# A gated recurrent-attention layer on one core: the up bias and zero rows in full-height matmuls, the state products of all heads in one piece, and new engine orders

## The chip, the cores and the metric

The kernel runs on 1 core of one Trainium2 chip. The metric is the device time of one launch in microseconds (us), lower is better. Five engines work side by side, each in its own program order: TensorE (PE, with its weight loads listed as PEld), VectorE (DVE), ScalarE (ACT), GpSimd (POOL) and SyncE (SP), which issues nearly all DMAs.

## What is computed

There are 8 batches of 256 tokens with 256 features. Each batch goes through a recurrent cell in attention form (8 heads of 32 features), then through a second block (attention of 16 heads over the heads of the same token, then a softly gated mixture of 8 experts), each with a residual.

```python
# first block, per batch: q = layernorm(x), k = v = ctx
cs = cumsum(log_sigmoid(fg)); log_D = cs_s - cs_t + ig_t        # masked to t <= s
C  = (q k^T / sqrt(32)) * exp(log_D - max(log_D))
h  = C v / (max(|sum C|, exp(-max)) + 1e-6)
x1 = x + tanh(g_xattn) * layernorm(h) * ln_scale
# second block, per token
h  = rmsnorm(layernorm(x1)) * gamma1
q  = h @ Wq + bq
kv = (h @ Wdown + bdown) @ Wup + bup                            # 64 -> 512
att = softmax(q k^T / 4) over the 16 heads of the token; out = att @ v
x2 = ln(x1) + out @ Wo + bo
h2 = rmsnorm(x2) * gamma2; gate = softmax(h2 @ Wg + bg)         # 8 experts
x  = x1 + tanh(g_ffn) * (x2 + sum_e gate_e * (h2 @ We_e))
```

## The kernel before

Every engine runs a hand-written list of pieces. `program(head, order, tail)` first yields a head list of (piece, batch), then goes through rounds s = 0, 1, ...: for each (piece, lag) of the order it yields the piece for batch s - lag, if that batch exists and was not in the head. So a software pipeline stands in five tables, `PE_ORDER`, `ACT_ORDER`, `DVE_ORDER`, `POOL_ORDER`, `SP_ORDER`, with their heads. Each engine takes its pieces strictly in order, and semaphores join them.

In one full round TensorE does, for up to four batches at different stages:

- X0 to X7 (lines 1391 to 1408, through `split_mm`, lines 1151 to 1155): the experts. Each is six matmuls of 128x512 (three products of high and low parts, two halves of the contraction) into one of two PSUM banks, `bank_x0` and `bank_x1`. VectorE adds each into `acc` with two instructions (pieces E0 to E7, line 1133).
- arg0, arg1 (lines 1272 to 1289): for a pair of heads the argument of the cell's exponential, as a bf16 product over 27 rows (`a_rows`, `m_rows`) and the mask (`ident_bf` times `mask4`, 128 rows). ScalarE takes the exponential (exp0, exp1).
- qk0, qk1 (line 1299): the cell's scores, 32 rows each; VectorE multiplies them with the exponential (score0, score1).
- state (line 1269): keys times values of the first 128 tokens, 128x132 per half, into `bank_o`; VectorE masks it to its diagonal blocks (mask, line 1033).
- pv0, pv1 (lines 1306 to 1319): for a pair of heads eight products of `cell` with `vals` (128x33 each, line 1313) and two products of the queries with `state` (128x66 each, line 1316), all into `bank_o`. ScalarE evicts in two instructions (pv_out0, pv_out1, lines 820 to 826); GpSimd scales and adds the state part (off, lines 649 to 657).
- hT, down, q, kv (lines 1231 to 1263): transposes of the normed x1, then Wdown, Wq and Wup. `down` gives 128 rows that hold its 64 results twice. `dt_hi` (ScalarE) and `dt_lo` (VectorE, lower 64 rows, the rounding remainder) make the f32r tile `dt`; kv multiplies it with `wu_hi` (128 rows) and its first 64 rows with `wu_lo`. Biases of q and up come from `bias_mm`: 3 rows of ones (`ones3`) times three bf16 parts of the bias (`bias3`), line 1160.
- sc_a, sc_b, pt_a, pt_b, val_a, val_b (lines 1320 to 1345): scores over heads, transposed softmax numerators, values. They need `q_grp` and `kv_all`, which SP regroups through DRAM (pieces qkv, lines 510 to 526); results go through DRAM again (o) before oT.
- oT, wo, h2T, gate, lgT: the output projection, the transposed h2, and the gate logits.

```python
pe.matmul(bank[:, :], dt[:, tk], wu_hi[:, :], start=True, stop=False, ...)
pe.matmul(bank[:, :], dt[0:L, tk], wu_lo[:, :], start=False, stop=False, ...)
bias_mm(bank[:, :], "up").then_inc(kv_done, 1)
```

That is the body of kv for one half of the tokens. The PSUM banks w0, w1, w2 are shared by many pieces; `fill(bank, sem, value)` makes a piece wait until the previous user of its bank has been read.

At the start of the run, before the rounds are full, stand the loads, the normalisation and transposition of all x and ctx, the gate rows (row_abs, row_scan, row_m on VectorE, row_a on GpSimd), the preparation of the weights (weights on ScalarE, w_lo on GpSimd), of the expert weights (we_hi, we_lo) and, in VectorE's piece bias, the split of the biases and the clearing of `kv_all`, `pt_hi`, `pt_lo`.

## Time and profile before

| | |
|---|---|
| time of 2 runs, median | 437.48 us (437.37 to 437.58) |
| the profiled execution, its own time | 437.48 us |
| its span, first to last instruction | 435.7 us |
| time outside the span | 1.8 us |
| granted TensorE clock, mean over the span | 0.867 of 2.4 GHz |
| busy: PE, DVE, ACT, POOL | 81%, 68%, 28%, 29% |

Matmuls overlap each other, so that their busy time is not their cost; the distance between the starts of two matmuls is. A row of the timeline gives start, duration, engine, line, operation, output<-inputs, shape and count, and in brackets the engine's idle time before it and what ended that. A granted clock of 1.00 is 2.4 GHz, 0.50 is 1.2 GHz.

### The profile page before, as it was taken

The numbers are of one execution on the slowest core, as the hardware profiler recorded it, in microseconds if no ns is written. First come the engines' busy times: TensorE is split into PE (matmuls) and PEld (weight loads), VectorE is DVE, ScalarE is ACT, GpSimd is POOL, SyncE is SP. The second block draws the span as 40 slices with busy tenths as digits, with TensorE's granted clock in tenths as the row PEclk, the third lists the DMA queues.
The fourth block names the chain that finished last, engine by engine and source line by source line (L and its number), as shares of the span: only waits on it lengthen the run. The fifth ranks groups of instructions, "written<-read, shape, count | busy, mean of one in ns | idle before, by whom it ended". The sixth has DMA issues, their size and how long they took to land.

```text
span 435.7 us, 8589 instructions
## 1 busy us (share of the span) xinstructions
PE 352.5 (81%) x3278; PEld 277.8 (64%) x3292; DVE 296.3 (68%) x663; ACT 120.2 (28%) x253; POOL 124.4 (29%) x197
## 2 busy tenths in 40 slices
PE   0356954985688799989989998999899978976866
...
GB/s 126 296 83 24 189 42 69 26 108 38 26 51 127 68 22 117 83 29 49 135 63 50 51 132 40 56 92 99 2 69 129 46 26 32 145 22 47 26 24 24
DMA packets 138345, 31.43 MB, mean 72 GB/s; under 512 B 120497, under 2 KB 136113, under 8 KB 138305
## 3 DMA queue, kind: packets, MB, share of 16 engines
...
## 4 chain that ended last, share of the span: by engine, by line
PE 63%; DVE 19%; issue 6%; POOL 4%; DMA 4%; ACT 2%; SPq 1%; POOLq 0%; DVEq 0%; ACTq 0%
PE w L1178 9%; PE bank_o L1313 7%; PE bank_x L1153 6%; PE bank_x L1154 6%; PE bank_x L1155 5%; PE bank_m L1299 4%; PE w L1153 4%; PE w L1155 3%; PE w L1154 3%; PE w L1167 2%; PE bank_o L1316 2%; PE w L1160 2%; DVE fbs L874 2%; PE w L1335 2%; DMA x_all<-in_x 2%
## 5 line engine op out<-in xcount | busy, mean ns | idle before, releaser
L1133 DVE SCALAR_TENSOR_TENSOR work<-bank_x,gate,work 128x256 f32<-128x256 f32 x128 | 61.1, 478 | 38.4 <-PE bank_x L1155 34.5
L1153 PE MATMUL bank_x<-we_hi,h_hi 128*128 128x512 f32 x128 | 59.7, 466 | 3.1 <-DVE work L1133 2.9
L707 POOL TENSOR_TENSOR gpw<-gmv 128x2 f32<-128x2 f32 x8 | 2.0, 246 | 189.3 <-DVE gmv L878 189.3
L1154 PE MATMUL bank_x<-we_lo,h_hi 128*128 128x512 f32 x128 | 54.0, 422 | 0.0
L1155 PE MATMUL bank_x<-we_hi,h_lo 128*128 128x512 f32 x128 | 53.2, 416 | 0.0
L1313 PEld LDWEIGHTS bank_o<-vals,cell 128*128 128x128 f32 x256 | 33.9, 211 | 4.2 <-issue 2.0
L1313 PE MATMUL bank_o<-vals,cell 128*128 128x33 f32 x256 | 34.4, 293 | 1.4 <-DVE cell L1044 1.4
L1153 PEld LDWEIGHTS bank_x<-we_hi,h_hi 128*128 128x128 f32 x128 | 27.1, 212 | 11.7 <-DVE work L1133 5.1
L1155 PEld LDWEIGHTS bank_x<-we_hi,h_lo 128*128 128x128 f32 x128 | 26.4, 206 | 6.4
L1154 PEld LDWEIGHTS bank_x<-we_lo,h_hi 128*128 128x128 f32 x128 | 27.2, 213 | 4.0
L1178 PE MATMUL w<-kv_all,pt_hi 128*32 128x128 f16 x512 | 23.2, 295 | 2.2 <-DVE pt_lo L1065 2.2
L1044 DVE SCALAR_TENSOR_TENSOR cell<-bank_m,decay 128x512 f32<-128x512 f32 x16 | 11.0, 687 | 19.9 <-PE bank_s L1299 19.5
L823 ACT ACTIVATE hm<-bank_o 128x264 f32<-128x264 f32 x16 | 6.3, 392 | 65.9 <-PE bank_o L1316 65.9
L1178 PE MATMUL w<-kv_all,q_grp 128*32 128x128 f16 (+1 forms) x768 | 23.9, 296 | 0.6 <-ACT en_t L773 0.6
L1299 PE MATMUL bank_m<-qt_all,ct_all 32*128 32x128 f32 x128 | 23.1, 331 | 1.2 <-ACT decay L816 1.2
L1167 PE MATMUL w<-ident,work 128*128 128x128 f32 x96 | 16.6, 301 | 8.2 <-DMA work<-o_dram 4.2
L1178 PEld LDWEIGHTS w<-kv_all,q_grp 128*32 128x32 f16 (+1 forms) x768 | 21.5, 115 | 2.4 <-issue 1.7
L1299 PE MATMUL bank_s<-qt_all,ct_all 32*128 32x128 f32 x128 | 23.1, 331 | 0.0
L1299 PEld LDWEIGHTS bank_m<-qt_all,ct_all 32*128 32x128 f32 x128 | 19.5, 229 | 5.3 <-issue 3.6
L1178 PE MATMUL w<-kv_all,pt_lo 128*16 128x128 f16 x256 | 20.6, 297 | 0.0
L1167 PEld LDWEIGHTS w<-ident,work 128*128 128x128 f32 x96 | 12.6, 155 | 12.0 <-DMA work<-o_dram 4.6
L1299 PEld LDWEIGHTS bank_s<-qt_all,ct_all 32*128 32x128 f32 x128 | 19.5, 229 | 0.0
...
## 6 DMA issues: line engine op xcount, KB each, us to landing
...
work<-in_x SPq DMA_DIRECT2D x8, 256.0 KB, 2.8
q_dram<-q_nat SPq DMA_DIRECT2D x8, 256.0 KB, 2.2
q_grp<-q_dram SPq DMA_DIRECT2D x8, 256.0 KB, 6.5
...
```

Of the source, the lines that this page charges most:

```text
L874: ins = dve.bn_stats(bn[:, j, :], src[:, j, :])
L1044: dve.scalar_tensor_tensor(out=cell[:, i, :], in0=bank_pair[i][:, :], scalar=QSCALE, in1=decay[:, i, :], op0=ALU.mult, op1=ALU.mult)\
L1133: dve.scalar_tensor_tensor(out=acc[:, j, :], in0=bank_x[k % 2][:, u * D:(u + 1) * D], scalar=gate[:, j, ex:ex + 1], in1=(base if ex == 0 e ...
L1153: pe.matmul(dst, a_hi, b_hi, start=start, stop=False, skip_group_check=True)
L1154: pe.matmul(dst, a_hi, b_lo, start=False, stop=False, skip_group_check=True)
L1155: return pe.matmul(dst, a_lo, b_hi, start=False, stop=stop, skip_group_check=True)
L1160: return pe.matmul(dst, ones3[:, :], bias3[:, off:off + size], start=False, stop=True, skip_group_check=True)
L1167: ins = pe.transpose(bank[:, c * S + j * P:c * S + (j + 1) * P], src[:, j, c * P:(c + 1) * P], ident[:, :])
L1178: ins = pe.matmul(bank[32 * j:32 * j + m, cols], x(4 * a + i, j, m), y[8 * j + 4 * a + i], start=(i == 0 and n == 0), stop=(i == 3 and n = ...
L1299: ins = pe.matmul(bank_pair[i][:, n * P:(n + 1) * P], ct_all[rows, c, cols], qt_all[rows, c, cols], start=(n == 0), stop=(n == NC * NJ - 1 ...
L1313: pe.matmul(bank_o[:, (2 * n + i) * VW:(2 * n + i + 1) * VW], cell[:, i, n * P:(n + 1) * P], vals_v[b % 2][:, j, c, 2 * p + i, :], start=T ...
L1316: ins = pe.matmul(bank_o[:, (8 + 2 * c) * VW:(10 + 2 * c) * VW], qt_all[:, c, b * S + P:(b + 1) * S], state[:, c, 2 * p:2 * p + 2, :].rear ...
```

## The change

Line numbers of the changed kernel are higher by 9 to 20.

1. **The up bias.** `wu_lo` gets 128 rows instead of 64. Rows 64 to 66 hold the three parts of the bias, the others zero. A new tile `dt_ones` holds the first 64 rows of `dt` and ones in its other 64; ScalarE writes it with one more 64x256 instruction in dt_hi. kv is then two matmuls per half instead of three. At the start, VectorE clears the new rows, makes `up_part` (one more copy), SP brings it in three small DMAs to rows of `kv_nat`, and ScalarE copies it once into `wu_lo`.
2. **Zero rows.** `a_rows`, `m_rows` and `bias3`, `ones3` get 128 rows; the added rows of `m_rows` and `bias3` are zero, and the arg pieces and q's bias multiply over all 128.
3. **The state products.** The two 128x66 products leave pv0 and pv1. A new piece past makes two products of 128x132 into `bank_o` for all heads, between pv0 and pv1; ScalarE evicts them in a new piece past_out, and pv_out0, pv_out1 are one instruction each.
4. **Orders.** All tables are new. The pipeline is as deep as before (in a round the same batches meet), but pieces move within it.

```diff
-PE_ORDER = [("hT", 3), ("X1", 5), ("arg1", 2), ("down", 3), ("q", 3), ("kv", 3), ("pv0", 2), ("X2", 5), ("X3", 5),
+PE_ORDER = [("X3", 4), ("oT", 3), ("X4", 4), ("past", 1), ("wo", 3), ("pv1", 1), ("X5", 4), ("X6", 4), ("X7", 4),
...
-        ones3 = sb("ones3", [3, P], BF16)
+        ones3 = sb("ones3", [P, P], BF16)
...
-        wu_lo = sb("wu_lo", [L, 2 * D], F32R)
+        wu_lo = sb("wu_lo", [P, 2 * D], F32R)
...
-        bias3 = sb("bias3", [3, NB], BF16)
+        bias3 = sb("bias3", [P, D], BF16)
...
-        m_rows = sb("m_rows", [32, NH, S], BF16)
-        a_rows = sb("a_rows", [32, S], BF16)
+        m_rows = sb("m_rows", [P, NH, S], BF16)
+        a_rows = sb("a_rows", [P, S], BF16)
...
+        dt_ones = sb("dt_ones", [P, S], F32R)
...
                 if piece == "off":
+                    pool.wait_ge(off_evict, b + 1)
                     pool.wait_ge(o_evict, 2 * (b + 1))
...
                 if piece == "dt_hi":
                     act.wait_ge(dn, b + 1)
                     wait(act, kv_done, NJ * b)
-                    act.activation(dt[:, :], w1[:, 0:S], ACT.Identity, bias=bd_col[:, 0:1]).then_inc(dn_hi, 1)
+                    if b == 0:
+                        act.wait_ge(bload, 16 * 6)
+                        act.activation(wu_lo[L:L + 3, :], up_rows, ACT.Copy)
+                    act.activation(dt[:, :], w1[:, 0:S], ACT.Identity, bias=bd_col[:, 0:1])
+                    act.activation(dt_ones[0:L, :], w1[0:L, 0:S], ACT.Identity, bias=bd_col[0:L, 0:1]).then_inc(dn_hi, 1)
...
-                    half = bank_o[:, 0:6 * 2 * VW].rearrange("p (k c x) -> p k c x", k=3, c=NC)
+                    half = bank_o[:, 0:4 * 2 * VW].rearrange("p (k c x) -> p k c x", k=2, c=NC)
                     act.activation(hm_v[:, :, :, 2 * p:2 * p + 2, :].rearrange("p j c k e -> p j c (k e)"),
-                                   half[:, 0:2], ACT.Copy)
-                    act.activation(off[:, :, 2 * p:2 * p + 2, :].rearrange("p c k e -> p c (k e)"),
-                                   half[:, 2], ACT.Copy).then_inc(o_evict, 1)
+                                   half, ACT.Copy).then_inc(o_evict, 1)
+                if piece == "past_out":
+                    act.wait_ge(past_done, b + 1)
+                    wait(act, cell_done, b)
+                    act.activation(off[:, :, :, :].rearrange("p c k e -> p (c k e)"), bank_o[:, 0:NC * HH * VW], ACT.Copy)\
+                       .then_inc(off_evict, 1)
...
+                    dve.memset(wu_lo[L:P, :].bitcast(F32), 0.0)
+                    dve.memset(dt_ones[L:P, :].bitcast(F32), 1.0)
+                    dve.memset(bias3[:, :], 0.0)
...
-                        ins = bias_mm(dst, "q")
+                        ins = pe.matmul(dst, ones3[:, :], bias3[:, :], start=False, stop=True, skip_group_check=True)
...
-                        pe.matmul(bank[:, :], dt[0:L, tk], wu_lo[:, :], start=False, stop=False, skip_group_check=True)
-                        bias_mm(bank[:, :], "up").then_inc(kv_done, 1)
+                        pe.matmul(bank[:, :], dt_ones[:, tk], wu_lo[:, :], start=False, stop=True, skip_group_check=True)\
+                          .then_inc(kv_done, 1)
...
+                if piece == "past":
+                    pe.wait_ge(state_ready, b + 1)
+                    fill(bank_o, off_evict, b + 1)
+                    for c in range(NC):
+                        ins = pe.matmul(bank_o[:, c * HH * VW:(c + 1) * HH * VW], qt_all[:, c, b * S + P:(b + 1) * S],
+                                        state[:, c].rearrange("p k e -> p (k e)"), start=True, stop=True)
+                    ins.then_inc(past_done, 1)
...
                             pe.matmul(bank_pair[i][:, j * NC * P:(j + 1) * NC * P],
-                                      a_rows[0:SLOPE + 3, j * P:(j + 1) * P],
-                                      m_rows_v[0:SLOPE + 3, :, hh, j * P:(j + 1) * P], start=(j == 0), stop=False,
+                                      a_rows[:, j * P:(j + 1) * P],
+                                      m_rows_v[:, :, hh, j * P:(j + 1) * P], start=(j == 0), stop=False,
```

**TensorE, from q's second bias to X2.** In a full round of the kernel before, q ends with a bias product, then come kv, pv0 with its state products, and X2 (`w` are the banks w0 to w2):

```order
L1160 MATMUL w<-bias,ones 128x256
L1260 MATMUL w<-wu_hi,dt 128x512
L1261 MATMUL w<-wu_lo,dt 128x512
L1160 MATMUL w<-bias,ones 128x512
L1260 MATMUL w<-wu_hi,dt 128x512
L1261 MATMUL w<-wu_lo,dt 128x512
L1160 MATMUL w<-bias,ones 128x512
L1313 MATMUL bank_o<-vals,cell 128x33 x8
L1316 MATMUL bank_o<-state,qt_all 128x66 x2
L1153 MATMUL bank_x<-we_hi,h_hi 128x512
```

The same place in the changed kernel:

```order
L1262 MATMUL w<-bias,ones 128x256
L1270 MATMUL w<-wu_hi,dt 128x512
L1271 MATMUL w<-wu_lo,dt_ones 128x512
L1270 MATMUL w<-wu_hi,dt 128x512
L1271 MATMUL w<-wu_lo,dt_ones 128x512
L1331 MATMUL bank_o<-vals,cell 128x33 x8
L1168 MATMUL bank_x<-we_hi,h_hi 128x512
```

Two matmuls of kv and the two state products are gone from here; the latter stand as one piece between X4 and wo.

**TensorE, where a round turns.** Before, h2T (the first row) is followed by the gate logits, then by sc:

```order
L1167 MATMUL w<-ident,work 128x128 x4
L1153 MATMUL w<-h_hi,wg_hi 32x256
L1154 MATMUL w<-h_lo,wg_hi 32x256
L1155 MATMUL w<-h_hi,wg_lo 32x256
L1153 MATMUL w<-h_hi,wg_hi 32x256
L1154 MATMUL w<-h_lo,wg_hi 32x256
L1155 MATMUL w<-h_hi,wg_lo 32x256
L1178 MATMUL w<-kv_all,q_grp 32x128 x8
L1178 MATMUL w<-kv_all,q_grp 16x128 x4
```

In the changed kernel h2T is followed by the 16 rows of sc, of which the last stands first here; then the gate logits, arg0 and pt_a (L1348):

```order
L1187 MATMUL w<-kv_all,q_grp 16x128 x4
L1168 MATMUL w<-h_hi,wg_hi 32x256
L1169 MATMUL w<-h_lo,wg_hi 32x256
L1170 MATMUL w<-h_hi,wg_lo 32x256
L1168 MATMUL w<-h_hi,wg_hi 32x256
L1169 MATMUL w<-h_lo,wg_hi 32x256
L1170 MATMUL w<-h_hi,wg_lo 32x256
L1302 MATMUL bank_m<-m_rows,a_rows 128x256 x2
L1302 MATMUL bank_s<-m_rows,a_rows 128x256 x2
L1307 MATMUL bank_m<-mask,ident_bf 128x512
L1307 MATMUL bank_s<-mask,ident_bf 128x512
L1348 MATMUL w<-ident,work 128x128 x4
```

The gate moved behind sc, arg0 from between X6 and X7 to here, and X0, which stood between sc and pt_a, to behind val_b.

**VectorE, at the start of the run.** Between score1 of batch 0 and that batch's cell (L962) stand, in the kernel before, the rest of the piece bias, with the clearing of three tiles, and row_abs of the later batches:

```order
L1044 SCALAR_TENSOR_TENSOR cell<-bank_s,decay 128x512
L943 TENSOR_SCALAR lst_row<-work,tx_col 128x256
L948 CAST bias_part<-bias_nat 16x48
L949 TENSOR_TENSOR bias_tmp<-bias_nat,bias_part 16x48
L950 CAST bias_part<-bias_tmp 16x48
L951 TENSOR_TENSOR bias_tmp<-bias_tmp,bias_part 16x48
L952 CAST bias_part<-bias_tmp 16x48
L954 MEMSET kv_all 128x4096
L955 MEMSET pt_hi 128x512
L956 MEMSET pt_lo 128x512
L920 SCALAR_TENSOR_TENSOR work<-work 48x256
L962 SCALAR_TENSOR_TENSOR nrm<-hm 128x16
```

In the changed kernel:

```order
L970 MEMSET pt_hi 128x512
L971 MEMSET pt_lo 128x512
L928 TENSOR_SCALAR xn<-x_all,mv,rstd 128x256 x4
L1059 SCALAR_TENSOR_TENSOR cell<-bank_m,decay 128x512
L1059 SCALAR_TENSOR_TENSOR cell<-bank_s,decay 128x512
L1048 TENSOR_TENSOR state<-bank_o,block_mask 128x264
L1059 SCALAR_TENSOR_TENSOR cell<-bank_m,decay 128x512
L1059 SCALAR_TENSOR_TENSOR cell<-bank_s,decay 128x512
L977 SCALAR_TENSOR_TENSOR nrm<-hm 128x16
```

The piece bias went ahead of the last xn and of score0. On the same engine row_scan of the later batches went from ahead of batch 0's norm to behind its kv_lo, and on GpSimd we_lo went from beside batch 1's x1 and norm to behind its y.

## Rows read from the trace of the kernel before

**Rows 1.** The page's part 1: busy time, share of the span, instructions.
```profile
PE 352.5 (81%) x3278; PEld 277.8 (64%) x3292; DVE 296.3 (68%) x663; ACT 120.2 (28%) x253; POOL 124.4 (29%) x197
```

**Rows 2.** Windows: a full round; busy us (count) of PE PEld DVE ACT POOL, clock, DMA.
```profile
229.00:270.00 41.00, 38.83 (x404) 31.27 (x402) 31.86 (x74) 11.61 (x26) 10.56 (x18) 0.92 0.48 72
```

**Rows 3.** Timeline: kv of one round and the matmul behind it.
```profile
245.30 0.50 PE L1260 MATMUL w<-wu_hi,dt 128*128 128x512 f32 x1
...
245.72 0.18 PEld L1261 LDWEIGHTS w<-wu_lo,dt 64*128 64x128 f32 x1 [0.24 <-issue]
245.72 0.50 PE L1261 MATMUL w<-wu_lo,dt 64*128 64x512 f32 x1
...
246.16 0.39 PE L1160 MATMUL w<-bias,ones 3*128 3x512 bf16 x1
...
247.64 1.19 PE L1313 MATMUL bank_o<-vals,cell 128*128 128x33 f32 x9
```

**Rows 4.** Timeline: two neighbouring matmuls of an expert piece.
```profile
240.79 0.39 PE L1154 MATMUL bank_x<-we_lo,h_hi 128*128 128x512 f32 x1
...
241.03 0.40 PE L1155 MATMUL bank_x<-we_hi,h_lo 128*128 128x512 f32 x1
```

**Rows 5.** Timeline: the bf16 mask and the weight load of the f32 matmul behind it.
```profile
264.76 0.38 PE L1288 MATMUL bank_s<-mask,ident_bf 128*128 128x512 bf16 x1 [0.16 <-issue]
264.76 0.19 PEld L1153 LDWEIGHTS bank_x<-we_hi,h_hi 128*128 128x128 f32 x1
```

**Rows 6.** Timeline: state, and pv1's state products with the matmul behind them.
```profile
233.56 0.61 PE L1269 MATMUL bank_o<-vals,kw 128*128 128x132 f32 x4
...
261.98 0.64 PE L1316 MATMUL bank_o<-state,qt_all 128*128 128x66 f32 x4
262.43 0.48 PE L1153 MATMUL bank_x<-we_hi,h_hi 128*128 128x512 f32 x1
```

**Rows 7.** Timeline: h2T and the first gate matmul.
```profile
266.37 0.60 PE L1167 MATMUL w<-ident,work 128*128 128x128 f32 x4
268.82 0.31 PE L1153 MATMUL w<-h_hi,wg_hi 128*32 128x256 f32 x1 [1.85 <-DVE h_lo L1101]
```

**Rows 8.** Windows behind pv0, in pv1, and of sc; the clock is third from the end.
```profile
208.70:212.10 3.40, 3.40 (x11) 2.82 (x11) 0.00 (x0) 0.56 (x2) 0.00 (x0) 0.50 0.49 172
219.50:222.00 2.50, 2.50 (x23) 2.46 (x22) 1.90 (x6) 0.28 (x1) 1.22 (x4) 1.00 1.83 79
228.80:231.60 2.80, 2.80 (x96) 2.58 (x92) 2.59 (x8) 0.47 (x1) 0.44 (x3) 0.57 0.00 0
```

**Rows 9.** Timelines of DVE and ACT: h2_lo, max_a, the first exponential, hT_lo.
```profile
226.95 0.88 DVE L1101 SCALAR_TENSOR_TENSOR h_lo<-w,g_col,h_hi 128x256 fp32r<-128x256 f32 x2 [0.24 <-ACT h_hi L853]
...
230.62 0.66 DVE L1051 TENSOR_REDUCE smax<-w 128x32 f32<-128x512 f32 x1
...
232.04 0.63 ACT L830 ACTIVATE work<-work 128x512 f32<-128x512 f32 x1 [2.77 <-DVE work L1053]
...
241.08 0.87 DVE L1007 SCALAR_TENSOR_TENSOR ht_lo<-w,g_col,ht_hi 128x256 fp32r<-128x256 f32 x2
```

**Rows 10.** Timelines of DVE and POOL at the start of the run.
```profile
57.83 0.34 DVE L943 TENSOR_SCALAR lst_row<-work,tx_col 128x256 f32<-128x256 f32 x1
...
65.10 0.19 DVE L962 SCALAR_TENSOR_TENSOR nrm<-hm 128x16 f32<-128x16 f32 x1
...
104.45 5.12 DVE L989 SCALAR_TENSOR_TENSOR wo_raw<-work,frs 128x256 f32<-128x256 f32 x2 [0.68 <-DVE work L979]
...
104.55 4.75 POOL L635 TENSOR_TENSOR we_lo<-we_raw,we_hi 128x2048 fp32r<-128x2048 f32 x1 [0.18 <-POOL frs L669]
```

**Rows 11.** Timeline of SP, and the page's DMA groups (last: us to landing).
```profile
251.14 0.46 SPq L520 DMA_DIRECT2D kv_dram<-kv_nat  x1
...
258.34 0.49 SPq L526 DMA_DIRECT2D q_grp<-q_dram  x1
...
q_grp<-q_dram SPq DMA_DIRECT2D x8, 256.0 KB, 6.5
```

More of the change, by code:

```diff
@@ new lines @@
+ACT_TAIL = []
+DVE_ORDER = [("E1", 4), ("E2", 4), ("score1", 1), ("E3", 4), ("oT_lo", 3), ("E4", 4), ("x2", 3), ("base", 3),
+             ("E5", 4), ("cell", 1), ("E6", 4), ("h2_lo", 3), ("x1", 1), ("max_a", 2), ("max_b", 2), ("E7", 4),
+             ("norm", 1), ("pt_lo_a", 2), ("sum_a", 2), ("pt_lo_b", 2), ("sum_b", 2), ("o_a", 2), ("o_b", 2),
+             ("score0", 0), ("mask", 0), ("lg_max", 3), ("hT_lo", 1), ("gate", 3), ("dt_lo", 1), ("E0", 3),
+             ("q_lo", 1), ("kv_lo", 1)]
@@ new lines @@
+DVE_HEAD = [("start", 0), ("stat", 0), ("xn", 0), ("stat", 1), ("xn", 1), ("stat", 2), ("row_abs", 0), ("stat", 3),
+            ("row_scan", 0), ("xn", 2), ("row_m", 0), ("bias", 0), ("xn", 3), ("score0", 0), ("mask", 0),
+            ("score1", 0), ("cell", 0), ("x1", 0), ("norm", 0), ("score0", 1), ("mask", 1), ("row_abs", 1),
+            ("hT_lo", 0), ("dt_lo", 0), ("q_lo", 0), ("kv_lo", 0), ("row_scan", 1), ("score1", 1), ("row_m", 1)]
+DVE_TAIL = []
+POOL_ORDER = [("off", 1), ("rms", 3), ("rs_a", 1), ("keys", 0), ("en", 0), ("rs_b", 1), ("y", 1)]
@@ L60 @@
+SP_HEAD = [("start", 0), ("gates", 0), ("weights", 0), ("rows0", 0), ("we", 0), ("vals", 0), ("bias", 0), ("x", 0),
+           ("rows", 0), ("vals", 1), ("gates", 1)]
 SP_TAIL = []
-LAST_LAG = 5
+LAST_LAG = 4
 class Chain:
```

88 lines of the change are left out of this document (33 added, 55 removed), and 4 rows, old and new, of the table PE_HEAD.

## The prediction

> **What bounds the kernel now.** I read the page's busy shares first: TensorE is busy 81% of the span, VectorE 68%, the others under 30% [rows 1]. Then windows of one round. From batch 1 on the run repeats a round of 40.9 us: kv starts at 245.30 in this one, and the same piece comes every 40.9 us. In it TensorE is busy 38.8 of 41 us and VectorE 31.9, at a mean clock of 0.92 [rows 2]. So TensorE's own sequence bounds a full round, and what it costs is read from the distance between starts. Five rounds are full; ahead of them lie some 143 us in which batches 0 and 1 go through one long chain of waits, and behind them some 90 us in which the pipeline empties.
>
> Four things in the round cost more than their arithmetic. (1) An expert matmul of 512 columns starts 0.24 us after the last [rows 4], but in kv the weight load stands idle 0.24 us and starts only with its matmul, 0.42 us after the last [rows 3]. The neighbours there have 128, 64 and 3 rows. (2) After h2T TensorE idles 1.85 us until VectorE has made h2_lo [rows 7]. (3) The granted clock is 0.50 for 3.4 us behind pv0 [rows 8], and 0.57 over sc, behind the wait of (2). (4) Each pv piece ends with two small state products, 0.45 us (261.98 to 262.43) [rows 6].
>
> **The change part by part, for a full round.**
>
> kv took 247.64 - 245.30 = 2.34 us [rows 3]. It becomes four matmuls of 128 rows and one type. At the experts' pace that is 4 x 0.24 = 0.95 us: -1.4. The bounds: if only the two bias matmuls go (some 0.31 each by the starts in rows 3) it is -0.6.
>
> Is it the number of rows? The mask is bf16 with 128 rows, and behind it the weight load of a 128-row f32 matmul starts with the mask's start, not behind its end [rows 5]; so the type alone does not stop the load, and between L1260 and L1261 the type does not change, only the rows [rows 3]. I take the rows as the cause. The Trainium skill points both ways. "TensorEngine Tiling", section Key Properties, says that a change of tiling mode (the array cut into 64 or 32 rows) drains the engine. "TensorE: Matmul & The Clock Gate", section LDWEIGHTS, says that only columns count and the contraction's rows do not; by that alone, zero rows would give nothing and kv -0.6. The load's own duration agrees with the second (0.18 us for 64 rows), the distance between starts with the first.
>
> q's two bias products (3 rows) and the two arg pieces (27 rows, then 128) have eight such borders. A border costs 0.24 - 0.02 before an f32 load; a bf16 load is shorter. I take 0.1 each: -0.8, bounds 0 and -1.5.
>
> The state products: 2 x 0.45 go, and one piece of two 132-column products comes, which is what state has: 0.45 (233.56 to 234.01; its row is x4) [rows 6]. -0.45. ScalarE loses one eviction. What is added is two more hand-overs of `bank_o`: past waits for pv0's eviction, pv1 for past's. Between pv0 and past stand X2, qk1, X3, oT, X4 (over 5 us), between past and pv1 stands wo, 12 matmuls (1.4 us), against an eviction of some 0.4: hidden. Were the cover gone, 0.5 us a round.
>
> dt_ones: one more 64x256 instruction on ScalarE, at most 0.5 us, before dt_lo, beside q's 1.6 us of matmuls: hidden, but barely.
>
> The gate wait: sc_a needs neither h2_lo nor w0, so it fills 1.45 of the 1.85 us [rows 7]; sc_b uses w0 and waits for the rest. -1.45.
>
> The clock: of the two pv pieces of a round, pv1, which stands between dense expert matmuls, keeps 1.00, and the one behind kv is followed by 3.4 us at 0.50 [rows 8]. After the change kv is as dense as the experts. So I expect this phase to go: half of 3.4 us, -1.7, bounds 0 and -1.7. The slow phase over sc costs sc nothing (2.8 us for 96 matmuls, the same as val at full clock) and X0 behind it 0.5: -0.5.
>
> Sum so far: -1.4 - 0.8 - 0.45 - 1.45 - 1.7 - 0.5 = -6.3, a round of 34.6 us for TensorE alone. VectorE's 31.9 us fit, but only just, and this is where the stall goes that was removed. VectorE must do h2_lo, x1 and max_a before ScalarE's exponential can free pt_a: from 226.95 to 232.04 + 0.63, 5.7 us [rows 9]. h2_lo starts 1.0 us after h2T, so pt_a can start 6.7 us after h2T. TensorE has sc (2.9), the rest of the wait (0.4), gate (0.8) and arg0 (0.9) in front of it and is there after 5.0, since X0 no longer stands between. +1.7. Behind it pt_b and val_a wait for soft_b and for norm and pt_lo_a, +0.8, and at the round's end h2 waits for rms, which GpSimd now does behind off, +0.9 (off 1.5 us and rms 2.1 us after pv1, against X5 to X7, 4.2 us). hT_lo comes 15.0 us after h2_lo [rows 9] and now has mask and lg_max ahead, 0.8 more: 1.0 + 15.0 + 0.8 = 16.8 us after h2T, while TensorE reaches down at 17.3; no further wait. +3.4 less 0.3 for what these waits share: +3.1.
>
> Round: -6.3 + 3.1 = -3.2, 37.7 us. Five rounds: -16.
>
> **The start.** Between score1 of batch 0 and its cell VectorE does bias and memsets, 57.83 to 65.10, 7.3 us [rows 10], while the cell's input is there at 63. In the change these run some 16 us earlier, while VectorE would wait. gates 3 also leaves the way of pv1, and row_scan of the later batches (2.9 us) leaves that of norm. I work out hT of batch 0 5.7 us earlier. Then x1 of batch 1 took 5.12 us beside GpSimd's we_lo of 4.75 us, where the same instruction takes 0.88 [rows 10]; we_lo now comes later: -4.2. Not all of it stays, because oT of batch 0 then waits for pv0 and qk1 of batch 2 at half clock, and h2 for off and rms. I take -8, bounds -2 (kv's share alone) and -14.
>
> **The end.** In the last two rounds sc no longer stands behind the wait and the gate (2.6 us), X0 leaves the path of pt_a (1.0), and the last lgT comes ahead of X0 (1.1). The DMA round trip of kv (below) takes back 0.5. -4.
>
> Sum: -16 - 8 - 4 = -28 of the span of 435.7, so 407.7, and with the 1.8 us outside it 409.5. The profiled execution took 437.48, the median itself, so no further step. I say **410 us**.
>
> **Rivals.** (A) *The slow clock stays.* TensorE now idles some 3 us in pieces around pt_a, and transposes and small matmuls stand there; a slow phase behind pv0 may also remain. For it: the present slow phases follow such stretches. Against it: pv1. 1.7 us a round and some at the start: 410 + 10 = 420.
>
> (B) *Rows do not matter*, only type or bank; the sentence of the skill on rows would then hold. kv gives -0.6 instead of -1.4 and the borders nothing: 1.6 us x 8 batches = 13, 423. Rows 3 and 5 speak against it.
>
> (C) *VectorE is the bound.* Its instructions wait for each other's ends; if it needs 31.9 us plus some 15% in waits and the pieces fall badly, rounds take 40 and only the two ends gain: 437.5 - 5 - 8 - 4 = 421, or, if the start gains only 2, 427.
>
> (D) *Slower: the round trip of keys and values.* From the issue of kv_dram to the landing of q_grp pass 258.34 + 6.5 - 251.14 = 13.7 us [rows 11]. It landed 4.8 us before sc (258.34 + 6.5 = 264.8; sc follows the gate, 268.82 + 0.8 = 269.6 [rows 7]). In the change sc stands 2.6 us earlier in a shorter round, while kv stands behind a longer VectorE chain: I find it landing 1 us before sc. If it lands late, TensorE, in order, stands still with all its pieces, and the clock falls behind the wait. Rounds get longer than 40.9 only when it lands over 3.2 us late; at 8 us late, five rounds cost 4.8 each, +24, against the 12 that the ends gain: 437.5 + 24 - 12 = 449.5. What speaks against it is that SP now issues it ahead of rows.
>
> **How the numbers follow.** Forecast 0.62 (410, its own range 403 to 417), A 0.15, B 0.05, C 0.15, D 0.03. Low end: all bounds of the start (-14) and no loss to the clock, 403. High end: A with some of C, 424. The measurement of this kernel can tell about 2% from no change, that is below 428.7 or above 446.2. Under 428.7 lie the forecast, A, B and nearly all of C: 0.92; within 2%: 0.06; slower: 0.02.
>
> **What would show it.** In the profile after: starts in kv 0.24 us apart and weight loads ahead of them (else B); a round of 37 to 38.5 us between equal pieces; no wait before gate, but one of 1 to 2 us before pt_a on ScalarE's exponential; clock 1.00 behind pv0 (else A); hT of batch 0 near 70 us instead of 75.8, and x1 of batch 1 at 0.9 us. The forecast is wrong if rounds take over 40 us, or if TensorE waits before sc on q_grp.

## The result: 400 us, and the profile after

The changed kernel takes 399.8 us (median of 11 runs, 397.1 to 401.8), beside 439.2 us for the kernel before on the same chip: ratio 0.910, 95% interval 0.906 to 0.914. A second series gave 400.7 us beside 438.7: 0.914 (0.910 to 0.917). So it is faster, as forecast, but by some 39 us and not by 28, and the time lies below the range of 403 to 424. Ratios, here and below, leave out executions that ran over 1.5% above the fastest of their kernel; the medians in us take them in.

The page and windows of the changed kernel, to be read beside [rows 1, 2, 8] (page: share of the span; windows: stretch, its length, busy us (count) of PE, PEld, DVE, ACT, POOL, clock, DMA share, GB/s):

```profile
PE 316.9 (80%) x3230; PEld 258.1 (65%) x3244; DVE 279.6 (71%) x667; ACT 118.3 (30%) x254; POOL 123.8 (31%) x197
...
PEclk9995776858896999999999999999999989999889
```

```profile
199.00:236.00 37.00, 34.42 (x398) 28.82 (x392) 30.35 (x73) 11.04 (x26) 10.09 (x19) 1.00 0.58 80
219.00:223.00 4.00, 4.00 (x37) 3.46 (x37) 3.32 (x7) 2.22 (x5) 0.00 (x0) 1.00 0.42 143
```

A full round is 37.0 us instead of 40.9, TensorE is busy 34.4 us of it instead of 38.8 of 41, and the clock is 1.00 throughout, also behind pv0 (219 to 223), where [rows 8] has 0.50. kv, beside [rows 3] (timeline of the changed kernel: start, duration, engine, line, operation, output<-inputs):

```profile
217.90 0.50 PE L1270 MATMUL w<-wu_hi,dt 128*128 128x512 f32 x1
218.24 0.39 PE L1271 MATMUL w<-wu_lo,dt_ones 128*128 128x512 f32 x1
218.46 0.40 PE L1270 MATMUL w<-wu_hi,dt 128*128 128x512 f32 x1
218.70 0.39 PE L1271 MATMUL w<-wu_lo,dt_ones 128*128 128x512 f32 x1
...
217.90 0.19 PEld L1270 LDWEIGHTS w<-wu_hi,dt 128*128 128x128 f32 x1
218.00 0.19 PEld L1271 LDWEIGHTS w<-wu_lo,dt_ones 128*128 128x128 f32 x1
218.24 0.19 PEld L1270 LDWEIGHTS w<-wu_hi,dt 128*128 128x128 f32 x1
```

The starts are 0.22 to 0.34 us apart, the load of L1271 (218.00) no longer waits for its matmul's turn (218.24), and pv0 follows at 218.93: kv takes 1.03 us, not 2.34. The waits of TensorE in the same round, beside [rows 7] (the bracket: idle time ahead, and what ended it):

```profile
200.74 1.58 PE L1187 MATMUL w<-kv_all,q_grp 128*32 128x128 f16 x48 [0.43 <-DVE h_lo L1116]
205.49 0.66 PE L1348 MATMUL w<-ident,work 128*128 128x128 f32 x4 [1.46 <-ACT work L841]
235.18 0.66 PE L1176 MATMUL w<-ident,work 128*128 128x128 f32 x4 [0.58 <-ACT work L857]
```

Together they are 2.47 us, where the round before had 2.17 (the 1.85 of [rows 7] and twice 0.16 ahead of a mask). The wait ahead of the gate has not gone; it has moved to sc_b (0.43), pt_a (1.46) and h2T (0.58).

Where did the 40.4 us between the two spans come from? One mark per batch serves to cut the run: the first matmul of wo. The span is then a start (to wo of batch 0), five rounds (to wo of batch 5), and an end. The last columns give the mean granted clock of the two stretches.

| kernel | start | five rounds | end | clock, start | clock, rounds |
|---|---|---|---|---|---|
| before | 133.5 | 205.7 | 96.5 | 0.76 | 0.89 |
| changed | 115.0 | 186.0 | 94.3 | 0.81 | 0.98 |
| difference (forecast) | -18.5 (-8) | -19.7 (-16) | -2.2 (-4) | | |
| s_data | 123.1 | 188.3 | 96.0 | 0.81 | 0.94 |
| s_order | 122.7 | 214.9 | 95.6 | 0.79 | 0.88 |

The last two rows belong to experiments below. The profiled execution of the changed kernel is one of its two fastest (397.2 us); that of the second series (span 398.8) has 117.0, 186.0 and 95.8. So the rounds repeat exactly, and start and end vary by some 2 us each: the start gained 16.5 to 18.5 us, the end 0.7 to 2.2. Both say where I was off: mostly in the start.

### The profile page after: what moved, and what is told of

The parts are those of the page before. It is cut to its first block, busy times and chain, and to the rows that moved or that the text cites. A ratio compares the mean times of both kernels' runs of the same rounds, so it can differ in the third digit from the quotient of the medians.

```text
span 395.3 us, 8522 instructions
## 1 busy us (share of the span) xinstructions
PE 316.9 (80%) x3230; PEld 258.1 (65%) x3244; DVE 279.6 (71%) x667; ACT 118.3 (30%) x254; POOL 123.8 (31%) x197
## 4 chain that ended last, share of the span: by engine, by line
PE 51%; DVE 16%; ACT 9%; DMA 8%; POOL 6%; issue 5%; SPq 3%; another core or an unknown queue 1%; DVEq 0%; POOLq 0%; ACTq 0%
PE bank_o L1331 7%; PE w L1187 7%; PE bank_x L1168 5%; PE bank_x L1170 4%; PE bank_x L1169 4%; PE w L1176 4%; PE bank_m L1318 4%; PE w L1348 3%; PE w L1168 2%; DMA o_dram<-work 2%; PE w L1169 2%; PE w L1170 2%; DVE fbs L885 2%; DMA x_all<-in_x 2%; DMA q_grp<-q_dram 2%
## 5 line engine op out<-in xcount | busy, mean ns | idle before, releaser
L1168 PE MATMUL bank_x<-we_hi,h_hi 128*128 128x512 f32 x128 | 55.2, 432 | 3.0 <-DVE work L1148 3.0
L1169 PE MATMUL bank_x<-we_lo,h_hi 128*128 128x512 f32 x128 | 51.3, 401 | 0.0
L657 POOL TENSOR_TENSOR off<-off,wg_b 128x264 f32<-128x264 f32 x8 | 5.8, 723 | 122.7 <-ACT hm L831 122.7
L1169 PEld LDWEIGHTS bank_x<-we_lo,h_hi 128*128 128x128 f32 x128 | 24.8, 194 | 3.5
L1176 PE MATMUL w<-ident,work 128*128 128x128 f32 x96 | 16.4, 297 | 13.3 <-ACT work L857 8.1
L1176 PEld LDWEIGHTS w<-ident,work 128*128 128x128 f32 x96 | 11.8, 149 | 19.0 <-ACT work L857 11.1
L1348 PE MATMUL w<-ident,work 128*128 128x128 f32 x64 | 11.7, 311 | 13.7 <-ACT work L841 13.7
L841 ACT ACTIVATE work<-work 128x512 f32<-128x512 f32 x16 | 10.0, 624 | 41.3 <-DVE work L1068 41.3
L1318 PE MATMUL bank_m<-qt_all,ct_all 32*128 32x128 f32 x128 | 20.2, 301 | 2.4 <-ACT decay L824 2.4
L1318 PEld LDWEIGHTS bank_m<-qt_all,ct_all 32*128 32x128 f32 x128 | 16.8, 201 | 6.0 <-ACT decay L824 3.9
L1318 PE MATMUL bank_s<-qt_all,ct_all 32*128 32x128 f32 x128 | 20.2, 302 | 0.0
L1348 PEld LDWEIGHTS w<-ident,work 128*128 128x128 f32 x64 | 7.4, 152 | 18.6 <-ACT work L841 17.8
```

Of the source, the lines that this page charges most:

```text
L657: pool.tensor_tensor(off_v, off_v, wg_b[:, 1, :].unsqueeze(2).to_broadcast([P, NH, VW]), ALU.mult)\
L841: act.activation(prob[:, a, :], prob[:, a, :], ACT.Exp, scale=HSCALE).then_inc(e_ready, 1)
L1168: pe.matmul(dst, a_hi, b_hi, start=start, stop=False, skip_group_check=True)
L1169: pe.matmul(dst, a_hi, b_lo, start=False, stop=False, skip_group_check=True)
L1176: ins = pe.transpose(bank[:, c * S + j * P:c * S + (j + 1) * P], src[:, j, c * P:(c + 1) * P], ident[:, :])
L1318: ins = pe.matmul(bank_pair[i][:, n * P:(n + 1) * P], ct_all[rows, c, cols], qt_all[rows, c, cols], start=(n == 0), stop=(n == NC * NJ - 1 ...
```

## Experiments

My theory was that full-height matmuls save TensorE's time and keep its clock, and that the orders then turn waits around with little net gain. The rival was that the orders hold the gain. Ratios are to the kernel before on the same chip; "start" and "rounds" are cut as in the table.

**The two halves of the change.** s_data is the kernel before, with its own orders and its state products per pair, plus the zero rows and the up bias in the low up weights:

> The kernel before with its own orders, with the zero rows (arguments, q bias) and the up bias in the low up weights alone; state products per pair as before. Theory 1 (the rows are worth what TensorE saves, and the clock behind pv0 follows): kv from 2.34 to about 1.0 us, the borders about -0.6 and the slow phase behind pv0 gone (-1.7) in each round, so rounds of 40.9 fall to 37.5-38.5 and the time to 414 +-4. Theory 2 (the rows save TensorE time, but other waits of the old order take it back): rounds stay above 39.8, time 428 or more, and the gain of the change lies in its orders.

Measured: 411.4 us, ratio 0.936 (0.931 to 0.941). Full rounds 37.3 to 37.6, as theory 1 had it.

s_kv is the same without the zero rows in arguments and q bias:

```diff
-  ins = pe.matmul(dst, ones3[:, :], bias3[:, :], ...)
+  ins = pe.matmul(dst, ones3[0:3, :], bias3[0:3, :], ...)
-  a_rows[:, j * P:(j + 1) * P], m_rows_v[:, :, hh, j * P:(j + 1) * P]
+  a_rows[0:SLOPE + 3, j * P:(j + 1) * P], m_rows_v[0:SLOPE + 3, :, hh, j * P:(j + 1) * P]
```

> The kernel before, own orders, with the up bias in the low up weights alone; arguments and q bias keep 27 and 3 rows. Of the 3.4 us a round that zero rows and up bias saved together, the borders in arguments and q were 0.75 in the changed kernel. Theory 1: kv's 1.3 us and the slow phase behind pv0 come from kv alone: rounds 38.2, time 417. Rival: the slow phase needs both to go: rounds 39.5 or more, time 425 or more.

Measured: 414.9 us, ratio 0.948 (0.942 to 0.953). Rounds 37.8 to 38.1 instead of 40.9: -3.0 for kv alone. The stretch behind pv0 (windows of s_kv):

```profile
198.50:203.00 4.50, 4.50 (x28) 3.92 (x28) 2.65 (x5) 0.57 (x3) 0.00 (x0) 1.00 0.39 130
```

So the 3.0 us are kv's own 1.3 and the 1.7 of the slow phase behind pv0, the two sizes that I had taken. h_xn, below, gives the 1.7 a second time: its rounds hold the same pieces as the kernel before, and two of them (from kv at 203.2 and at 284.8), with no slow phase behind pv0, take 39.2 us instead of 40.9. So the short matmuls of kv do not bring the slow phase every time.

s_order is the reverse: the changed kernel with 27-row arguments, a 3-row q bias and kv with a 64-row low product and a 3-row bias:

```diff
-  pe.matmul(bank[:, :], dt_ones[:, tk], wu_lo[:, :], start=False, stop=True, ...)
+  pe.matmul(bank[:, :], dt[0:L, tk], wu_lo[0:L, :], start=False, stop=False, ...)
+  pe.matmul(bank[:, :], ones3[0:3, :], up3[:, :], start=False, stop=True, ...)
```

> The changed kernel's orders and its one piece of state products, with 27-row arguments, a 3-row q bias and a separate 3-row up bias behind 64-row low up weights. Theory 1: each batch costs 1.3 us (kv) and 0.6 (borders) more, and a slow phase behind pv0 comes back: rounds of 37.0 become 39 to 40.5, time 415 to 424. Theory 2: the orders hold the gain, rounds under 37.8, time under 406.

Measured: 433.4 us (430.3 to 438.3), ratio 0.984 (0.978 to 0.991), worse than theory 1 had it. Rounds from kv to kv are irregular, 40.7 to 45.4 us. Windows of s_order, one stretch at nearly full clock and two slow ones:

```profile
155.00:200.00 45.00, 42.72 (x413) 32.87 (x414) 33.19 (x77) 14.14 (x30) 10.10 (x18) 0.96 0.52 78
200.00:208.00 8.00, 8.00 (x35) 6.09 (x34) 3.64 (x7) 0.71 (x2) 0.00 (x0) 0.57 0.81 122
241.00:252.00 11.00, 11.00 (x47) 8.87 (x47) 4.97 (x10) 1.96 (x5) 0.00 (x0) 0.53 0.94 120
```

Behind kv and pv0 the clock stays at half for 7 to 10 us on end in dense work, three times in the five rounds, where the kernel before had 3.4 us. The new orders, with the state products in one piece, gain 10.8 us in the start and lose 9.2 in the rounds.

**One part undone in the changed kernel.**

> The changed kernel with only the zero rows taken back (arguments of 27 rows, q bias of 3 rows); up bias stays in the low up weights. If borders of row height cost 0.1 us each as predicted, eight of them: rounds +0.8, time +6 (406). If the number of rows does not matter: time within 1 us of 400.

Measured: 407.8 us, with executions from 404.1 to 412.8, ratio 0.920 (0.915 to 0.925). The profiled one took 404.1: rounds 37.7 to 37.8, +0.7 each, clock 0.98. The borders are worth about what I said. Between s_kv and s_data they are worth 0.5.

u_up takes back only the kv part of the s_order edit:

> The changed kernel with only the up bias taken back out: kv is three matmuls a half again, of 128, 64 and 3 rows. Theory 1: kv from 1.03 to about 2.3 us, rounds +1.3 (38.3), time +10 (410); and if dense matmuls before pv0 are what keeps the clock at 1.00 behind it, a phase at 0.50 comes back there and rounds are +2.5 to +3 (about 39.7), time +20 (420). Rival: kv's gaps lie beside a wait of another engine, time under 403.

Measured: 415.7 us, ratio 0.945 (0.940 to 0.950); rounds between 39.6 and 43.1, clock 0.89. Its profiled execution was 6 us above its median, so its rounds are read as no more than "irregular and near 40".

u_past puts two state products back into each pv piece and ScalarE's two evictions with them:

> The changed kernel with the state products taken back into the two pv pieces, and ScalarE's evictions as before. As predicted, 2 x 0.45 us instead of one piece of 0.37-0.45: TensorE +0.45 to +0.5 a round, rounds 37.5, time +4 (404). Rival: the piece past cost hand-overs of bank_o that its removal gives back, time the same within 1 us.

Measured: 408.5 us, ratio 0.935 (0.929 to 0.941); rounds 38.4, which is +1.4 and not +0.5. Timeline of u_past, pv1's products and the next h2T:

```profile
238.66 0.64 PE L1335 MATMUL bank_o<-state,qt_all 128*128 128x66 f32 x4
...
244.68 0.66 PE L1176 MATMUL w<-ident,work 128*128 128x128 f32 x4 [1.18 <-ACT work L857]
```

h2T waits 1.18 us instead of 0.58; the kernel before has no wait there at all. The products and the second eviction stand in the chain pv1, ScalarE, off and rms on GpSimd, h2, h2T; in the changed kernel the products and their eviction are done before pv1.

a_gate has the gate ahead of sc again:

```diff
- ("h2T", 3), ("sc_a", 2), ("sc_b", 2), ("gate", 3), ("arg0", 0),
+ ("h2T", 3), ("gate", 3), ("sc_a", 2), ("sc_b", 2), ("arg0", 0),
```

> The changed kernel with gate back ahead of sc in every round. Theory 1 (the slow phases follow waits of TensorE): TensorE waits 1.9 us for h2_lo ahead of gate, sc comes 2.6 us later, but pt_a's wait of 1.46 us falls away, so the waits alone give +0.4 a round (403); and if a wait of that length brings the slow phase over sc back, as before, that is +1 more a round, time 406 to 410. Theory 2 (the clock follows only the density of kv): rounds 37.4, time 403.

Measured: 402.1 us, ratio 0.919 (0.915 to 0.922); rounds 37.1 to 37.2. The wait and slow phases over sc came back (about 3.4 us each, from 168 and from 205), as theory 1 had it, but they cost at most 0.1 a round and not 1. The waits trade places; the timeline of a_gate has no wait before pt_a and this one before gate:

```profile
278.55 0.31 PE L1168 MATMUL w<-h_hi,wg_hi 128*32 128x256 f32 x1 [1.84 <-DVE h_lo L1116]
```

Its interval overlaps that of the second series of the changed kernel. In the profiles it loses 2 us in the five rounds, 1.7 of them in the first (39.6 us from wo to wo, against 37.9).

**Rows, type, and the clock.** kv64 goes one step further than u_up and leaves the up bias out altogether:

```diff
-  pe.matmul(bank[:, :], ones3[0:3, :], up3[:, :], start=False, stop=True, ...)
```

> The changed kernel with the low product of kv on 64 rows and no up bias at all (left out of keys and values): four matmuls as in the changed kernel, one type, only the rows differ. If the number of rows makes the border (my step): starts 0.43 apart instead of 0.24, kv about 1.7 us instead of 1.03, rounds +0.7; and if small gaps there are enough to bring the slow clock back behind pv0, rounds irregular at 38 to 40 (time 407 to 415). If rows do not matter: starts 0.24 apart, time within 1% of 400.

Measured: 409.2 us, ratio 0.929 (0.923 to 0.936). The profiled execution is the longest of the four (413.9 us); what it shows of the clock is one execution's. Timeline and windows of kv64:

```profile
222.76 0.48 PE L1267 MATMUL w<-wu_hi,dt 128*128 128x512 f32 x1
223.17 0.50 PE L1268 MATMUL w<-wu_lo,dt 64*128 64x512 f32 x1
223.60 0.50 PE L1267 MATMUL w<-wu_hi,dt 128*128 128x512 f32 x1
224.03 0.49 PE L1268 MATMUL w<-wu_lo,dt 64*128 64x512 f32 x1
```

```profile
186.70:190.00 3.30, 3.30 (x23) 2.81 (x22) 2.32 (x4) 2.08 (x4) 0.00 (x0) 1.00 0.69 227
224.60:228.00 3.40, 3.40 (x21) 3.09 (x22) 2.21 (x4) 2.03 (x4) 0.00 (x0) 0.83 0.65 201
228.00:234.00 6.00, 6.00 (x29) 4.48 (x28) 2.67 (x5) 0.00 (x0) 0.00 (x0) 0.53 0.65 127
```

The starts are 0.41 to 0.43 us apart: with one type, the rows make the border. And the clock does not always do the same. kv starts at 147.2, 185.0, 222.8, 263.6, 304.6: rounds of 37.8, 37.8, and then 40.9, 40.9, with nothing different but the clock behind pv0, which was 1.00 in one round (186.7) and half in the next (from 227 on). The same piece order keeps full speed or falls for 6.8 us.

kv_bf adds this behind each low product of kv in the changed kernel:

```diff
+  for z in range(2):
+      ins = pe.matmul(bank[:, z * D:(z + 1) * D], ones3[:, :], bias3[:, :], ...)
```

> The changed kernel with four more 128-row bf16 matmuls of 256 columns in kv (they add the q bias to keys and values, which changes the output): more work and two changes of type for each half, but no change of rows. If only rows make a border: +4 x 0.12 = 0.5 us, kv about 1.5 us, no slow phase in full rounds, rounds 37.5, time 404. If the type makes it: kv over 2 us and slow phases as with the 3-row bias, time 412 or more.

Measured: 403.5 us, ratio 0.918 (0.911 to 0.925); rounds 37.5, clock 1.00 behind pv0 (223.9 to 228). More work and more changes of type cost only their 0.5 us.

**The start.** a_bias_late moves bias and memsets back between score1 and cell of batch 0, with their DMAs last on SP; a_welo moves `("we_lo", 0)` back behind `("rs_a", 1)` on GpSimd:

> The changed kernel with bias and memsets back between score1 and cell of batch 0, and their DMAs last on SP. They take 7.0 us from 52.9, the cell's input is there at 57.7: the cell of batch 0 +2.2, hT of batch 0 at 69 instead of 66.8. If the head's gain is mostly what VectorE has in its way, the time is +2 to +3. If it is mostly the clock (31.6 us lost in slow phases of the span against 58.1 before, most of that difference ahead of 150 us), nothing is lost beyond those 2 us unless a slow phase is added.

Measured: 402.0 us, ratio 0.919 (0.915 to 0.924), 1.3 to 2.2 us over the changed kernel; the cell of batch 0 starts 2.9 us later (60.6 against 57.7). The start is 120.7 in the profiled execution, the longest of its four (405.0).

> The changed kernel with GpSimd's low expert weights of batch 0's round put back behind rs_a of batch 1, where x1 of batch 1 runs on VectorE. Predicted term: that x1 goes from 0.88 to about 5.1 us (+4.2) and pt_a of batch 0 (96.5) to about 100.7, of which most reaches the end: time +4. Rival: GpSimd's own chain or the clock hides it, time +1 or less.

Measured: 404.6 us, ratio 0.923 (0.920 to 0.927), start 122.0. Timeline of GpSimd and VectorE in a_welo:

```profile
92.54 4.75 POOL L638 TENSOR_TENSOR we_lo<-we_raw,we_hi 128x2048 fp32r<-128x2048 f32 x1 [0.18 <-POOL frs L673]
...
92.46 5.12 DVE L1004 SCALAR_TENSOR_TENSOR wo_raw<-work,frs 128x256 f32<-128x256 f32 x2 [0.68 <-DVE work L994]
```

h_before and h_xn move pieces in the kernel before (in h_before the DMAs of bias go behind vals of batch 0 on SP, too):

```diff
h_before, VectorE
- ("row_m", 0), ("xn", 3), ("score0", 0), ("mask", 0), ("score1", 0), ("bias", 0),
+ ("row_m", 0), ("bias", 0), ("xn", 3), ("score0", 0), ("mask", 0), ("score1", 0),
h_before, GpSimd
- ("rs_a", 1), ("we_lo", 0), ("en", 2), ("rs_b", 1), ("we_lo", 1)
+ ("rs_a", 1), ("en", 2), ("rs_b", 1), ("we_lo", 0), ("we_lo", 1)
h_xn, GpSimd
- ("rstd", 0), ("consts", 0), ("rstd", 1),
+ ("rstd", 0), ("rstd", 1), ("consts", 0),
```

> The kernel before with only two things moved in its start: bias and memsets ahead of xn of batch 3 (their DMAs behind vals on SP), and both low expert weights behind rs_b of batch 1 on GpSimd. From rows of the kernel before: the cell of batch 0 starts 2 us earlier (its input is there at 63, VectorE at 65.1), x1 of batch 1 4.2 us and its norm 2.4 us shorter: -5 to -7, time 431. If the head's gain of some 19 us comes from the clock and from rows instead, it is under -3 (435 or more). Rounds stay 40.9.

Measured: 444.8 us, ratio 1.012 (1.003 to 1.020): slower, a miss. Timeline of TensorE in h_before:

```profile
46.38 1.11 PE L1167 MATMUL bank_x<-ident,xn 128*128 128x128 f32 x4 [7.23 <-DVE xn L914]
```

The 6.7 us of bias work now stand ahead of xn of batch 3, and in the old order TensorE turns that xn before anything of batch 0 can go on. The changed kernel also moved xT of batch 3 behind qk0 of batch 0; without that, moving the bias only moves the wait, and the cell of batch 0 starts at 74.3 instead of 65.1. The other move did what was expected: x1 of batch 1 takes 0.88 us, and from sc to pt_a of batch 0 pass 6.9 us instead of 11.5.

> The kernel before with one move: GpSimd's consts behind rstd of batch 1, as in the changed kernel, so that its affine_select no longer runs beside xn of batch 0 on VectorE. xn of batch 0 falls from 3.85 to 1.38 us; it is the first link of the start's chain. If that delay reaches the end: -2.5, and up to -5 with the clock (434). If later waits (rows of batch 0 over DMA) hide it: no change (438).

Measured: 435.3 us, ratio 0.995 (0.992 to 0.998); the cell of batch 0 starts at 64.2 instead of 65.1. Timeline of VectorE in h_xn:

```profile
13.39 1.38 DVE L914 TENSOR_SCALAR xn<-x_all,mv,rstd 128x256 f32<-128x256 f32 x4 [1.57 <-POOL rstd L600]
...
20.93 5.54 DVE L914 TENSOR_SCALAR xn<-x_all,mv,rstd 128x256 f32<-128x256 f32 x4
```

xn of batch 0 is short, but consts now meets xn of batch 1, 5.54 us: the collision has moved one batch on. In the changed kernel xn of batch 1 takes 1.93.

s_data_welo is s_data with the GpSimd move of h_before:

> s_data (orders of before, zero rows and up bias) with both low expert weights behind rs_b of batch 1 on GpSimd. In s_data x1 of batch 1 still takes 5.22 us beside we_lo and the norm 3.17. Both fall to 0.88 and 0.73: pt_a of batch 0 4.3 us earlier, time 404 to 407 against 411. If instead the wait for q_grp (5.4 us before sc of batch 0) or the clock holds the start: under -2.

Measured: 408.8 us, ratio 0.930 (0.921 to 0.938), which overlaps that of s_data: inconclusive in size, and above the 404 to 407 that were expected. In its profile x1 of batch 1 takes 0.88 us and its norm 2.46, and from sc to pt_a of batch 0 pass 3.9 us instead of 7.1; yet the start is 123.4, as that of s_data (123.1). The reason lies ahead of the cell of batch 0, where the two kernels do not differ at all. It starts at 64.5 in s_data_welo and at 60.8 in s_data. The same window of s_data, then of s_data_welo (clock third from the end):

```profile
45.00:52.00 7.00, 7.00 (x76) 5.68 (x74) 1.63 (x3) 2.68 (x7) 4.62 (x7) 1.00 0.30 95
```

```profile
45.00:52.00 7.00, 7.00 (x41) 4.50 (x40) 1.63 (x3) 2.01 (x5) 5.59 (x8) 0.53 0.42 133
```

A slow phase that one execution had and the other had not moved everything behind it by 3.7 us, and hid what x1 had gained.

**Filling the wait before pt_a.** x0_only moves one piece of the changed kernel, x0_b one more on VectorE; x0_b5 is x0_b again:

```diff
x0_only, TensorE
- ("arg0", 0), ("pt_a", 2), ... ("val_b", 2), ("X0", 3), ("hT", 1),
+ ("arg0", 0), ("X0", 3), ("pt_a", 2), ... ("val_b", 2), ("hT", 1),
x0_b, VectorE as well
- ("score0", 0), ("mask", 0), ("lg_max", 3), ("hT_lo", 1), ("gate", 3),
+ ("score0", 0), ("hT_lo", 1), ("mask", 0), ("lg_max", 3), ("gate", 3),
```

> The changed kernel with X0 ahead of pt_a in every round, and VectorE's hT_lo ahead of mask and lg_max. X0 takes 1.4 us and fills TensorE's wait of 1.46 us before pt_a; hT then comes 1.4 us earlier and hT_lo 1.0, so rounds of 37.0 become about 36.1 and the time 394. Rival: VectorE's sequence holds hT_lo where it was, down waits instead, rounds within 0.2 of 37.0.

Measured: 400.8 us, ratio 0.911 (0.905 to 0.917); rounds 36.5, not 36.1, and a first round of 40.0 us against 37.9. So x0_b, x0_only and the changed kernel were measured together on one chip, with more executions:

> The changed kernel itself, on the same chip as the two that follow: about 400, the yardstick for them. Its slow phases in the start are expected to differ from one execution to the next (its runs so far lay between 397.1 and 401.8).

> The changed kernel with X0 ahead of pt_a and VectorE's order left alone. TensorE's 1.46 us ahead of pt_a are filled, but hT_lo stays behind mask and lg_max on VectorE, so down waits for it: rounds 36.9 to 37.0, time as the changed kernel's.

> x0_b once more with more rounds: rounds of 36.5 against 37.0 in the profiles should give five times 0.5 and a little at the end: 2 to 3 us under the changed kernel of the same chip (0.993 to 0.995 of it). If not, the start, where x0_b had more slow phases (40.0 us lost against 31.6), takes it back.

Measured: after_5 400.7 us, ratio 0.914 (0.910 to 0.917); x0_only 398.2 us, 0.908 (0.905 to 0.911); x0_b5 398.0 us, 0.909 (0.905 to 0.913). Timeline of x0_only:

```profile
203.90 0.58 PE L1168 MATMUL bank_x<-we_hi,h_hi 128*128 128x512 f32 x1
...
205.71 0.66 PE L1348 MATMUL w<-ident,work 128*128 128x128 f32 x4
...
215.10 0.39 PE L1168 MATMUL w<-ht_hi,wd_hi 128*128 128x256 f32 x1 [0.38 <-DVE ht_lo L1022]
```

X0 fills the wait, pt_a follows without one, and down waits 0.38 us for ht_lo: rounds of 36.4. The expectation for x0_only was wrong: hT_lo holds back a third of the gain, not all of it, and moving it earlier adds nothing that can be measured. x0_only and x0_b5 are the fastest kernels of this study, 2.5 and 2.7 us under the changed kernel; the interval of x0_only just touches that of the changed kernel of the same series.

## Why the prediction was too small

**The round, -3.2 forecast, -3.9 measured.** Term by term:

- kv: -1.4 forecast, -1.3 by the starts. Shown by kv64 to be the rows, so rival B falls. Here the Trainium skill's "TensorEngine Tiling (Array Packing)", section Key Properties (a change of tiling mode drains the engine), agrees with the trace (0.41 to 0.43 us between starts with 64 rows among 128, 0.22 to 0.24 without); the sentence in "TensorE: Matmul & The Clock Gate", section LDWEIGHTS, holds for the duration of one load (0.18 us for 64 rows, 0.19 for 128) and not for the distance between starts.
- Borders in q and the arguments: -0.8, measured 0.7 (u_rows) and 0.5 (s_kv against s_data).
- The clock behind pv0: -1.7, measured -1.7 (s_kv: 3.0 less kv's 1.3; h_xn: 40.9 less 39.2).
- The other terms together: -0.45 - 0.5 - 1.45 + 3.1 = +0.7 forecast, -0.5 measured, since the data edits alone (s_data) bring the round to 37.5 and the changed kernel has 37.0. For the state products: a round of s_data without a slow phase (37.3 us from kv at 265.1) has 2.24 us of waits, the changed kernel's 2.47, so that the rest of the round is 0.5 us shorter; this fits, but was not measured apart. X0 at half clock was worth 0 to 0.3 and not 0.5 (rounds of s_data with such a phase take 37.3 to 37.6). The waits were mis-sized: I had 3.5 us of them after the change (0.4 + 1.7 + 0.8 + 0.9 - 0.3) against 1.85 before, and there are 2.47. Before pt_a it is 1.46 (forecast 1.7), at sc_b 0.43 (0.4), before h2T 0.58 (0.9), before pt_b and val_a nothing (0.8).

u_past measures +1.4 for taking the state products back, but that is their price in the new order: 0.6 us of it is h2T's longer wait, 0.5 the products, and the other 0.3 was not taken apart. In the old order nothing waited at h2T. I had called ScalarE's eviction "one less" without following who waits for it. a_gate shows that the gate's move by itself is worth nothing, since it turns 1.84 us of waiting into 0.43 and 1.46.

So kv, the borders and the clock of the round were read rightly, and what I had too large were the new waits. Over five rounds, of which the first is longer (42.0 before, 37.9 after), it made -19.7 instead of -16.

**The start, -8 forecast, -18.5 measured (-16.5 in the second series).** This is the step that failed; it lies beyond my own bound of -14. I had added up two waits of VectorE, taken part of them away again, and put the clock of the start and all but 2 us of the data edits ("kv's share alone") at nothing. The orders alone bring -10.8 (s_order), the data edits alone -5.7 (s_kv) or -10.4 (s_data). Of the last, 3.7 are the slow phase that s_data happened not to have; without them it is some -6.7, and with the orders' -10.8 that makes -16.5 to -17.5, about what was measured. In the changed kernel (timelines of VectorE, then TensorE), beside [rows 10]:

```profile
57.70 0.19 DVE L977 SCALAR_TENSOR_TENSOR nrm<-hm 128x16 f32<-128x16 f32 x1 [4.81 <-POOL hm L660]
...
65.97 0.73 DVE L1015 TENSOR_SCALAR work<-work,fmv,frs 128x256 f32<-128x256 f32 x2 [2.02 <-POOL frs L686]
...
92.41 0.88 DVE L1004 SCALAR_TENSOR_TENSOR wo_raw<-work,frs 128x256 f32<-128x256 f32 x2 [0.68 <-DVE work L994]
```

```profile
66.76 1.12 PE L1176 MATMUL w<-ident,work 128*128 128x128 f32 x4 [0.99 <-DVE work L1015]
...
89.15 1.11 PE L1187 MATMUL w<-kv_all,q_grp 128*32 128x128 f16 x32 [2.39 <-DMA q_grp<-q_dram]
...
96.49 0.66 PE L1348 MATMUL w<-ident,work 128*128 128x128 f32 x4 [3.39 <-ACT work L841]
...
115.05 0.39 PE L1168 MATMUL w<-wo_hi,ot_hi 128*128 128x256 f32 x1 [0.96 <-DVE ot_lo L1095]
```

The cell of batch 0 starts at 57.7 instead of 65.1, hT of batch 0 at 66.8 instead of 75.8 (-9.0; I had -5.7), pt_a of batch 0 at 96.5 instead of 112.8 (-16.3), wo at 115.0 instead of 133.5. What I left out:

- The slow phase ahead of the cell of batch 0. From 46 to 51 us the clock is 0.50 in the profiles of the kernel before, h_before, h_xn, s_kv and s_data_welo, and 1.00 in s_data and in all fourteen with the new orders. s_data against s_data_welo prices it at 3.7 us at the cell. Bias and memsets are another 2.9 (a_bias_late). Together they are 6.6 of the 7.4 us. Which of the moves keeps the slow phase away was not tested.
- The data edits between kv and pt_a of batch 0: 25.0 us in s_kv (82.9 to 107.9), 29.4 before (83.4 to 112.8). That is 4.4 of the 5.7 us; beyond kv's own 1.3 a piece it was not taken apart.
- xn of batch 0, the first link, took 3.85 us beside GpSimd's consts, and 1.38 now: -2.5. I had it in the trace and did not put it into the sum. But little of it reaches the cell: xn is 1.38 in h_xn and 1.93 in s_kv, and the cell starts 0.9 and 0.2 us earlier. In h_xn, where consts then meets the next xn, the time falls by 0.5%.
- x1 of batch 1: I took 4.2 us and then let part of it go. The norm behind it also stood beside a low expert weight (3.17 us, now 0.73). a_welo, which restores only the first (its norm stays at 0.73), gives back 5 to 7 us of the start and 1.0 to 1.3% of the time: nothing of this term is lost in the new order.
- The queue of SP. In the kernel before the gates' rows of the second group wait for TensorE's gates 3, and the arguments of batch 1 stand behind them on SP; this wait is gone in the changed kernel. How much of it reached the end was not tested; s_data still has all of it (timeline of TensorE before):

```profile
68.23 0.60 PE L1283 MATMUL bank_m<-m_rows,a_rows 27*128 27x256 bf16 x2 [7.39 <-DMA a_rows<-a_part]
```

- The clock over the whole start rises from 0.76 to 0.81. 133.5 us at 0.76 is 32 us lost, 115 at 0.81 is 22. Counted over TensorE's busy time alone, in windows of 1 us, it is 24 and 16. That bounds it at some 8 us, which include the 3.7 above and can't be added to the other parts, since part of it lies where TensorE was not what the others waited for. How much the rest was worth stays open.

**The end:** -4 forecast, -2.2 measured (-0.7 in the second series). TensorE waits 1.7 us for q_grp before the last sc, where I had taken 0.5 for the round trip. No experiment took the end apart further.

**The signs and the rivals.** Starts in kv, the clock behind pv0, no wait before gate, 1 to 2 us before pt_a, and x1 at 0.9 us came as written; the round (37.0, not 37 to 38.5) just, hT of batch 0 (66.8, not near 70) not. Rival A did not come about here, but s_order, u_up and kv64 show that it lay close by. With 64 rows instead of 128 in two matmuls it is back in three rounds of five in one execution (kv64), at 3.1 us a round where it falls; in s_order it costs 3.8 (43.0 - 37.2 less 2.0 of kv and borders). That is about twice the 1.7 that I gave it. C did not: VectorE is busy 30.4 of 37.0 us, though its chain h2_lo, x1, max_a sets pt_a's wait. D did in part: 5.1 us of waits for q_grp, before sc of batches 0, 1 and 7, none in a full round.

**Data and orders are not a sum.** In the rounds the data edits alone give -17.4 and the orders alone +9.2; both give -19.7. The orders need the dense kv. Without it they run at a clock of 0.88, as the kernel before (0.89), but the slow phases then fall mostly behind pv0, on expert matmuls, where kv64 lost 3.1 us in a phase of 6.8 at half clock; before, half of them lay over sc.
